# Softmax denominators of an attention kernel: applied by diagonal matmuls that also turn the probabilities, in place of a transposed reciprocal

## The chip, the cores and the metric

The kernel runs on the 8 cores of one Trainium2 chip. Each core computes two of the 16 batch items and nothing is exchanged between cores. The metric is the device time of the slowest core in microseconds (us). Engines: PE is TensorE, DVE VectorE, ACT ScalarE, POOL GpSimd, SP SyncE; PEld is TensorE's weight load.

## The reference

Three sublayers on x of 16 x 512 tokens x 128 features: half a routed feed-forward (8 experts, the top 2 of a softmax gate), causal attention, and half the feed-forward again. The change is inside the attention, which is, in float32:

```python
scores = jnp.einsum('bhqd,bhkd->bhqk', Q, K)                  # 16 heads of width 64, rotary on half of it
scores = jnp.where(causal, -jnp.inf, scores) / sqrt(DK)
attn = jax.nn.softmax(scores, axis=-1)
out = jnp.einsum('bhqk,bhkd->bhqd', attn, V)
out = out.transpose(0, 2, 1, 3).reshape(B, S, H * DK)
return jnp.einsum('bsh,dh->bsd', out, W_o)
```

The softmax divides row q of the exponentials by their sum over k, the denominator of (head, q).

## The kernel before

The heads go in pairs: 8 pairs for each of the core's 2 batch items, so 16 pairs in a row (`body`, one turn of its loop for a pair). The queries are 4 tiles of 128 rows. Query tile i sees i + 1 key tiles of 128 columns, so one head has 10 blocks of 128 x 128 and a pair 20. The tiles are worked in three units, `UNITS = [[3], [2, 0], [1]]`, of 4, 4 and 2 blocks a head.

For one pair and unit: `scores` (L496) lets TensorE write the scores into a PSUM bank, the two heads side by side on 64 rows each. `maxima` (L1073, VectorE) adds the mask and takes the negative maximum of each row; it writes the negated scores into `probs` in SBUF. `exps` (L744, ScalarE) makes exponentials of them in place and adds up each row into `den`. `turn_probs` (L510, TensorE) transposes each 128 x 128 block by `pe.transpose` against the identity into the same PSUM bank, and `copy_pt` (L756, ScalarE) copies it to `probsT`. When all three units of a pair are there, `weigh_values` (L527, TensorE) multiplies V with `probsT` into bank 7: rows are (head, value column), columns are queries.

The result is not yet divided. `invert` (VectorE, L1083 and L1086), after the last exponential of the pair, takes the reciprocals of the 8 denominators of each partition (4 tiles x 2 heads) and spreads them over 512 columns of `inv_wide`. `spread_den` (TensorE, L538) transposes `inv_wide` in 4 blocks into a shared bank, `copy_r` (ScalarE, L766) copies that to `R`, and `normalise` (VectorE, L1098) multiplies bank 7 by `R` into `OT`. `out_project` (L558) takes `OT` two pairs at a time through the output weights, as full fp32 matmuls with a stationary and a moving tile of 128 x 128.

Each engine's order is written out by hand in its own `body`; semaphores join them. In TensorE's, one pair's turn is: scores of unit 0, transposes of unit 2 of the pair before, the query projection for two pairs ahead, scores of unit 1, the key projection, `weigh_values` of the pair before, transposes of unit 0, `spread_den`, scores of unit 2, transposes of unit 1. In between, at the places "mid", "post", "end" and "late", stand extra units of work by the table `EXTRAS`: values (V), expert products (Y, three fp32r matmuls, L384 to L386), output projections (O), transposes for the layer norms (T), router logits (L). The projections are L472, L473 and L476. VectorE also rotates queries and keys (L1032, L1033), and GpSimd ends the rotation with two operations of 128 x 512 for each (L1238, L1242). The units outside the scores share banks 3 and 4 in turn, in the order that `whole_order` gives; a unit waits until the reader of its bank's last unit is done.

At the end `epilogue` keeps the clock up with 12 products of zeros (L391), finishes the last pair (`finish_attention`, L1108) and runs the last feed-forward.

Of the kernel before, what the change touches and what calls it, by code (L numbers as in the profile page):

```python
# [8 lines left out]
ALU = mybir.AluOpType  # L9
# [3 lines left out]
P = 128  # L13
# [108 lines left out]
def before(p):  # L122
    return (0, p - 1) if p else (-1, NPAIR - 1)
# [7 lines left out]
def whole_order():  # L131
    order = list(PROLOGUE)
    for b in range(B):
        for p in range(NPAIR):
            started = not b == p == 0
            sh, pn = after(p, 2)
            qk = [("Q", b + sh, pn), ("K", b + sh, pn)] if b + sh < B else []
            q, k = qk[:1], qk[1:]

            def slot(name):  # L140
                return [(kind, b + x, i) for kind, x, i in extras(p, name, b == 0, b == B - 1)]

            sh, pp = before(p)
            if started:
                order += q + slot("mid") + k + [("R", b + sh, pp)] + slot("post") + slot("end") + slot("late")
            else:
                order += slot("mid") + slot("post") + slot("end") + qk + slot("late")
    return order + [("R", B - 1, NPAIR - 1)] + [(k, B - 1, i) for k, _, i in EPILOGUE]

# [10 lines left out]

READER = {"V": "act", "R": "act", "L1": "act", "L2": "act"}

# [28 lines left out]
def build(nc, x, w_qkv, w_o, w_r, w_i, w_out, cos_q, sin_q, cos_k, sin_k, ident_d, rank_d, mask_d, out):  # L191
    outer = ExitStack()
    with outer:
# [23 lines left out]
        with ExitStack() as st:  # L217
            def asb(name, shape, dt=F32):
                return sb(name, shape, dt, st)

            def asem(name):
# [49 lines left out]
            inv_den = asb("inv_den", [P, QT, 2])  # L271
            inv_wide = asb("inv_wide", [P, QT, P])
            R = asb("R", [P, S])
            OT = asb("OT", [P, NPAIR, S])
# [46 lines left out]
                asem(n) for n in ("scores_ready", "max_done", "exp_done", "pt_ready", "pt_copied"))  # L321
            pv_ready, inv_done, wide_done, o_done = (
                asem(n) for n in ("pv_ready", "inv_done", "wide_done", "o_done"))
            O_BANK = 7
# [25 lines left out]
            def unit_bank(pair, u, a):  # L350
                return banks[:, UNIT_BANKS[unit_no(pair, u, a) % len(UNIT_BANKS)], :]

            def sums(pair, n):
# [16 lines left out]
            with nc.Block() as block:  # L370

                @block.tensor
                def _(pe):
# [139 lines left out]
                    def weigh_values(b, sh, p, start=False):  # L513
# [16 lines left out]
                        mm.then_inc(pv_ready, 1)  # L530

                    def spread_den(b, sh, p):

                        o = claim("R", b, sh, p)

                        pe.wait_ge(wide_done, pair_no(b, sh, p) + 1)
                        for i in range(QT):
                            mm = pe.transpose(o[:, i * P:(i + 1) * P], inv_wide[:, i, :], ident[:, :])  # L538
                        mm.then_inc(shared_ready, 1)

# [82 lines left out]
                    def body(b, first, last):  # L623
                        for p in range(NPAIR):
# [17 lines left out]
                            turn_probs(b, 0, p, 0)  # L642
                            if started:
                                spread_den(b, sh, pp)
                            scores(b, p, 2)
# [8 lines left out]
                    def epilogue():  # L654
                        keep_warm(claim("R", B - 1, 0, NPAIR - 1), WARM_PROBS)
                        turn_probs(B - 1, 0, NPAIR - 1, 2)
                        spread_den(B - 1, 0, NPAIR - 1)
# [13 lines left out]
                def _(act):  # L671
# [135 lines left out]
                    def body(b, first, last):  # L807
                        for p in range(NPAIR):
# [15 lines left out]
                            if started:  # L824
                                copy_r(b, sh, pp, first and p == 1)
                            run(extras(p, "post", first, last), b, first)
# [6 lines left out]
                    def epilogue():  # L833
                        copy_pt(B - 1, 0, NPAIR - 1, 2)
                        copy_r(B - 1, 0, NPAIR - 1)
# [12 lines left out]
                def _(dve):  # L848
# [228 lines left out]

                    def invert(b, sh, p):

                        k = pair_no(b, sh, p)  # L1080

                        dve.wait_ge(exp_done, unit_no(k, 2, 1) + 1)
                        dve.reciprocal(inv_den[:, :, :], den[:, p % 2, :, :]).then_inc(inv_done, 1)  # L1083

                        dve.wait_ge(inv_done, k + 1)
                        dve.tensor_copy(inv_wide[:, :, :].rearrange("p i (a d) -> p i a d", a=2),  # L1086
                                        inv_den[:, :, :].unsqueeze(3).broadcast_to([P, QT, 2, DK])).then_inc(wide_done, 1)

                    def normalise(b, sh, p, start=False):


                        dve.wait_ge(pv_ready, pair_no(b, sh, p) + 1)

                        dve.wait_ge(shared_read_act, shared.read["act"]("R", b, sh, p))
                        if p % 2 == 0 and not start:

                            dve.wait_ge(shared_ready, shared.ready("O", b, sh - 1, p // 2))
                        dve.tensor_tensor(OT[:, p, :], banks[:, O_BANK, :], R[:, :], ALU.mult).then_inc(o_done, 1)  # L1098

                    def finish_attention(b, p):  # L1100


                        dve.wait_ge(pv_ready, pair_no(b, 0, p) + 1)

                        dve.wait_ge(shared_read_act, shared.read["act"]("R", b, 0, p))
                        for half in range(2):
                            tok = slice(half * S // 2, (half + 1) * S // 2)
                            dve.tensor_tensor(OT[:, p, tok], banks[:, O_BANK, tok], R[:, tok], ALU.mult).then_inc(o_done, 1)  # L1108
                        early, late = slice(0, S // 2), slice(S // 2, S)
# [69 lines left out]
                    def body(b, first, last):  # L1179
                        for p in range(NPAIR):  # L1180
# [19 lines left out]
                            if started:  # L1200
# [22 lines left out]
                def _(pool):  # L1223
# [60 lines left out]
                    def run(units, b, closing=False):  # L1284
                        for kind, sh, i in units:
                            if closing:

                                pool.wait_ge(wide_done, B * NPAIR)
                            if kind[0] == "Y" and i % 2:
                                add_up(kind[1:], b, sh, i // 2)  # L1290
# [159 lines left out]
```

## Time and profile before

| | |
|---|---|
| Median of 3 runs | 265.1 us (264.59 to 265.69) |
| The profiled execution's own time | 264.73 us |
| Its span, slowest core (core 1) | 262.9 us |
| Spans of all cores | 258.3 to 262.9 us |
| Granted TensorE clock, mean of each core | 0.975 to 0.991 of full speed |
| Busy, share of the span | PE 92%, PEld 62%, DVE 70%, ACT 60%, POOL 48% |
| Attention with its extras, from the first scores to the last `weigh_values` | 34 to 241 us |

Busy time is the union of an engine's instructions. TensorE's are pipelined, and their ends are modelled, so that one record's own length (about 0.28 us for a block of 128 columns) is longer than the time to the next one. The pace is therefore read from the chain of waits, whose pieces are steps in time. A transpose is one record there, a full fp32 matmul two.

### The profile page before, as it was taken

Reading aid. Unit: us, or ns where it says so; the run is one execution under the profiler, and the core shown is the slowest. Engines: PE = TensorE matmul, PEld = TensorE weight load, DVE = VectorE, ACT = ScalarE, POOL = GpSimd, SP = SyncE. Lnnn points to the kernel's source line nnn. Section 1 sums busy time; section 2 is a strip of 40 time slices with the busy share of each in tenths; the row PEclk is TensorE's granted clock in tenths of the full one; section 3 lists DMA queues with packets and bytes.
Section 4 is the critical chain, followed back from the end, with each engine's and each line's share of the span. In section 5 each row is a group of like instructions: output and inputs, shape, how many; then the busy total and the mean of one; then the engine's idle time right before and its main releaser. Section 6 shows DMA issues by size and latency. Waiting matters only on the chain.

```text
span 262.9 us, 4478 instructions; the slowest of 8 cores (258.3 to 262.9 us)
## 1 busy us (share of the span) xinstructions
PE 241.5 (92%) x1429; PEld 162.8 (62%) x1429; DVE 185.2 (70%) x625; ACT 158.8 (60%) x488; POOL 125.4 (48%) x124
## 2 busy tenths in 40 slices
PE   7899987799999999989999997998999979999980
PEld 6687855366656767646575855554767646577760
DVE  2697785767996768886848389668476984641696
ACT  1355239168767465677677746676665768571733
POOL 2044357764768487817254336072452520413574
PEclk9999999799999999999999999799999999999996
DMA  5990000000000000000000000000000000000011
GB/s 97 310 324 17 0 0 1 0 2 0 1 4 0 0 2 1 1 2 0 2 0 0 1 2 1 0 2 0 0 4 0 0 0 4 0 4 0 0 40 40
DMA packets 4326, 5.69 MB, mean 22 GB/s; under 512 B 592, under 2 KB 2896, under 8 KB 4176
## 3 DMA queue, kind: packets, MB, share of 16 engines
q1 hardware_dynamic: 3744, 5.22, 6.8%
q10 hardware_dynamic: 560, 0.20, 0.3%
q8 instruction: 11, 0.18, 0.3%
q14 instruction: 11, 0.09, 0.1%
HBM read 4.89 MB, written 0.52 MB: 21 GB/s over the span
## 4 chain that ended last, share of the span: by engine, by line
PE 65%; DVE 19%; ACT 5%; issue 4%; POOL 3%; DMA 2%; SPq 0%; DVEq 0%; POOLq 0%
PE banks L496 14%; PE banks L527 11%; PE banks L510 10%; PE banks L391 6%; PE banks L558 5%; DVE probs L1073 4%; PE banks L384 3%; DVE rot L1033 3%; PE banks L472 3%; PE banks L385 3%; PE banks L386 3%; ACT probs L744 2%; DMA probsT<-in_L_ffn_Wo_dram 2%; PE banks L473 2%; PE banks L476 2%
## 5 line engine op out<-in xcount | busy, mean ns | idle before, releaser
L744 ACT ACTIVATE probs<-probs,negmax 128x512 f32<-128x512 f32 (+3 forms) x128 | 70.5, 554 | 28.4 <-DVE negmax L1073 28.3
L1073 DVE CUSTOM_DVE_ANT_0 probs<-banks,causal 128x512 f32<-128x512 f32 (+3 forms) x128 | 56.2, 486 | 36.7 <-PE banks L496 36.6
L1238 POOL TENSOR_TENSOR rot<-rot,tables 128x512 f32<-128x512 f32 x30 | 38.8, 1293 | 65.6 <-DVE rot L1033 64.4
L756 ACT ACTIVATE probsT<-banks 128x512 f32<-128x512 f32 (+3 forms) x128 | 47.6, 433 | 34.5 <-PE banks L510 34.4
L496 PE MATMUL banks<-rot 64*128 64x512 f32 (+3 forms) x256 | 48.8, 480 | 4.4 <-ACT probsT L756 4.4
L510 PEld LDWEIGHTS banks<-ident,probs 128*128 128x128 f32 x320 | 35.6, 143 | 20.9 <-issue 17.4
L510 PE MATMUL banks<-ident,probs 128*128 128x128 f32 x320 | 47.2, 284 | 0.0
L1242 POOL TENSOR_TENSOR rot<-rot 128x512 f32<-128x512 f32 x30 | 38.4, 1281 | 2.4
L527 PE MATMUL banks<-probsT,V 128*64 128x512 f32 (+3 forms) x256 | 38.0, 439 | 0.1
L496 PEld LDWEIGHTS banks<-rot 64*128 64x128 f32 x256 | 21.0, 187 | 21.3 <-issue 8.4
L527 PEld LDWEIGHTS banks<-probsT,V 128*64 128x64 f32 x256 | 17.0, 136 | 22.5 <-issue 19.6
L391 PE MATMUL banks<-zeros 128*128 128x512 f32 x93 | 25.3, 420 | 1.3 <-POOL zeros L1312 1.3
L744 ACT ACTIVATION_READ_ACCUMULATOR probs<-probs,negmax 128x1 f32 x128 | 24.3, 190 | 0.0
L1256 POOL TENSOR_TENSOR Z<-Z 128x512 f32<-128x512 f32 x8 | 10.7, 1338 | 27.3 <-DVE Z L989 25.9
L1033 DVE STREAM_SHUFFLE rot<-banks 128x512 f32<-128x512 f32 x30 | 22.1, 736 | 0.0
L391 PEld LDWEIGHTS banks<-zeros 128*128 128x128 f32 x93 | 18.4, 203 | 5.4 <-POOL zeros L1312 1.3
L1032 DVE TENSOR_TENSOR rot<-banks,tables 128x512 f32<-128x512 f32 x30 | 20.6, 688 | 1.3 <-PE banks L476 1.3
L1229 POOL TENSOR_TENSOR rstd<-var_eps,minus_half 128x4 f32<-128x4 f32 x6 | 6.1, 1019 | 20.9 <-DVE var_eps L895 20.9
L472 PE MATMUL banks<-xT_hi,W_hi 128*128 128x512 f32 x32 | 15.8, 493 | 0.0
L558 PE MATMUL banks<-WoT,OT 128*128 128x128 f32 x128 | 15.7, 276 | 0.0
L558 PEld LDWEIGHTS banks<-WoT,OT 128*128 128x128 f32 x128 | 15.1, 192 | 0.3 <-issue 0.2
L384 PE MATMUL banks<-M_hi,xT_hi 128*128 128x512 f32 x32 | 13.7, 429 | 0.5 <-DVE xT_lo L916 0.5
(100 smaller groups left out, 341.4 us busy)
## 6 DMA issues: line engine op xcount, KB each, us to landing
wn<-in_L_attn_W_qkv_dram SPq DMA_DIRECT2D x1, 1024.0 KB, 8.0
probsT<-in_L_ffn_Wi_dram SPq DMA_DIRECT2D x2, 256.0 KB, 5.1
probsT<-in_L_ffn_Wo_dram SPq DMA_DIRECT2D x2, 256.0 KB, 5.6
wn<-in_L_attn_W_qkv_dram SPq DMA_DIRECT2D x1, 512.0 KB, 10.9
WoT<-in_L_attn_W_o_dram SPq DMA_DIRECT2D x1, 512.0 KB, 11.2
tables<-in_cos_q_dram SPq DMA_DIRECT2D x1, 256.0 KB, 8.2
tables<-in_sin_q_dram SPq DMA_DIRECT2D x1, 256.0 KB, 8.5
tables<-in_cos_k_dram SPq DMA_DIRECT2D x1, 256.0 KB, 8.7
```

The costliest lines, as they stand in the source:

```text
L391: pe.matmul(o, zeros[:, 0:P], zeros[:, :], start=True, stop=True)
L472: pe.matmul(o, W_hi[:, w, cols], xT_hi[""][:, :], start=True, stop=False)
L496: mm = pe.matmul(unit_bank(pair, u, a)[:, at:at + n], rot[OWN[a], r, 0, q], rot[OWN[a], r, 2, 0:n], start=(i == UNITS[u][0]), stop=(i == U ...
L510: mm = pe.transpose(unit_bank(pair, u, a)[:, to:to + P], probs[:, a, at:at + P], ident[:, :])
L527: mm = pe.matmul(banks[a * DK:(a + 1) * DK, O_BANK, j * P:S], V[:, j, hd * DK:(hd + 1) * DK], probsT[:, a, j, j * P:S], start=(j == 0), st ...
L558: mm = pe.matmul(o[:, i * P:(i + 1) * P], OT[:, p, i * P:(i + 1) * P], WoT[:, p, :], start=(p == pairs[0] and (i == 0 or last and i == QT ...
L744: ex = act.activation(probs[:, a, cols], probs[:, a, cols], ACT.Exp, scale=-1.0, bias=negmax[:, a, i:i + 1], accum_out=den[:, p % 2, i, a: ...
L756: cp = act.activation(probsT[:, a, 0:i + 1, i * P:(i + 1) * P], of.rearrange("p (j c) -> p j c", c=P), ACT.Copy)
L1033: dve.stream_shuffle(rot[:, r, n + 1, :], o, mask=swap).then_inc(shared_read_dve, 1)
L1073: mx = dve.tensor_tensor_reduce(probs[:, a, cols], unit_bank(pair, u, a)[:, at:at + (i + 1) * P], causal[:, S - (i + 1) * P:S], -1.0, 3e38 ...
L1238: pool.tensor_tensor(rot[:, r, n + 1, :], rot[:, r, n + 1, :], tables[:, n + 1, :], ALU.mult).then_inc(sin_done, 1)
L1242: pool.tensor_tensor(rot[:, r, n, :], rot[:, r, n, :], rot[:, r, n + 1, :], ALU.add).then_inc(qk_sum, 1)
```

## The change

`spread_den`, `copy_r`, `normalise`, `inv_wide` and `R` are gone, and R is gone from the order of the shared banks. For each unit VectorE now writes a diagonal matrix per (tile, head) with the reciprocals on its diagonal (`diag`), and `turn_probs` is a normal fp32 matmul of the block with that diagonal: stationary `probs`, moving `diag`, the same 128 x 128 sizes. `copy_o` (ScalarE) copies bank 7 to `OT` in the place of `copy_r`; in the last pair VectorE copies it in two halves. `turn_probs` waits for `diag_done`, so for VectorE, and no longer for the exponentials directly, and for both heads at once. In VectorE's order `invert` is now called three times in a pair: for unit 0 and unit 1 behind `maxima` of unit 1, with the key rotation between them, and for unit 2 behind the "end" extras.

```diff
-                order += q + slot("mid") + k + [("R", b + sh, pp)] + slot("post") + slot("end") + slot("late")
+                order += q + slot("mid") + k + slot("post") + slot("end") + slot("late")
...
+            diag = asb("diag", [P, QT, 2, P])
...
+                        pe.wait_ge(diag_done, diags(pair, u))
                         for a in heads:
-                            pe.wait_ge(exp_done, unit_no(pair, u, a) + 1)
...
-                                    mm = pe.transpose(unit_bank(pair, u, a)[:, to:to + P], probs[:, a, at:at + P], ident[:, :])
+                                    mm = pe.matmul(unit_bank(pair, u, a)[:, to:to + P], probs[:, a, at:at + P],
+                                                   diag[:, i, a, :], start=True, stop=True)
...
-                    def copy_r(b, sh, p, start=False):
-                        o = bank_of("R", b, sh, p)
-                        if not start:
-                            act.wait_ge(o_done, pair_no(b, sh, p))
-                        act.activation(R[:, :], o, ACT.Copy).then_inc(shared_read_act, 1)
+                    def copy_o(b, sh, p, start=False):
+                        act.wait_ge(pv_ready, pair_no(b, sh, p) + 1)
+                        if p % 2 == 0 and not start:
+                            act.wait_ge(shared_ready, shared.ready("O", b, sh - 1, p // 2))
+                        act.activation(OT[:, p, :], banks[:, O_BANK, :], ACT.Copy).then_inc(o_done, 1)
...
+                    def invert(b, sh, p, u):
+                        n = pair_no(b, sh, p)
+                        of = slice(UNITS[u][-1], UNITS[u][0] + 1, 2)
+                        dve.wait_ge(exp_done, unit_no(n, u, 1) + 1)
+                        dve.reciprocal(inv_den[:, of, :], den[:, p % 2, of, :]).then_inc(inv_done, 1)
+                        dve.wait_ge(inv_done, diags(n, u))
+                        by_tile = [P, len(UNITS[u]), 2, P]
+                        dve.tensor_tensor(diag[:, of, :, :], ident[:, :].unsqueeze(1).unsqueeze(1).broadcast_to(by_tile),
+                                          inv_den[:, of, :].unsqueeze(3).broadcast_to(by_tile), ALU.mult
+                                          ).then_inc(diag_done, 1)
...
                             maxima(b, p, 1)
+                            invert(b, 0, p, 0)
                             if started and more:
                                 rotate(b, nsh, pn, 2)
+                            invert(b, 0, p, 1)
...
-                            if started:
-                                normalise(b, sh, pp, first)
                             run(extras(p, "end", first, last), b)
+                            invert(b, 0, p, 2)
                             own(b, p, "e", first, last)
-                            invert(b, 0, p)
...
-                        keep_warm(claim("R", B - 1, 0, NPAIR - 1), WARM_PROBS)
+                        keep_warm(claim("O", B - 1, 0, NPAIR // 2 - 1), WARM_PROBS)
```

## Rows read from the trace of the kernel before

**Rows 1.** the page's busy times; columns: busy time, share of the span, instructions.

```profile
PE 241.5 (92%) x1429; PEld 162.8 (62%) x1429; DVE 185.2 (70%) x625; ACT 158.8 (60%) x488; POOL 125.4 (48%) x124
```

**Rows 2.** TensorE's chain of waits, 50 to 130: start us, us, what, matmul records.

```profile
99.09 0.87 PE banks L510 x8
...
118.62 2.31 PE banks L527 x16
120.93 1.02 PE banks L510 x8
121.95 0.44 PE banks L538 x4
122.39 0.63 PE banks L496 x4
...
124.04 1.79 PE banks L558 x16
125.83 1.06 PE banks L496 x4
...
127.47 0.23 PE banks L472
```

**Rows 3.** groups by form: line, engine, shapes, records | busy us, mean ns | idle before.

```profile
L510 PE MATMUL banks<-ident,probs 128*128 128x128 f32 x320 | 47.2, 284 | 0.0
...
L1098 DVE TENSOR_TENSOR OT<-banks,R 128x512 f32<-128x512 f32 x15 | 10.3, 684 | 0.0
L766 ACT ACTIVATE R<-banks 128x512 f32<-128x512 f32 x16 | 9.7, 604 | 0.0
...
L538 PE MATMUL banks<-ident,inv_wide 128*128 128x128 f32 x64 | 9.6, 273 | 0.0
...
L1086 DVE COPY inv_wide<-inv_den 128x512 f32<-128x512 f32 x16 | 7.3, 457 | 0.5
...
L1083 DVE RECIPROCAL inv_den<-den 128x8 f32<-128x8 f32 x16 | 3.2, 198 | 3.8 <-ACT probs L744 3.8
...
L936 DVE TENSOR_TENSOR ge<-ge,rank_table 128x256 f32<-128x256 f32 x4 | 1.7, 422 | 0.0
```

**Rows 4.** busy time by stretches of the span, all engines, granted clock behind them.

```profile
130.10:142.10 12.00, 11.98 (x74) 7.51 (x75) 7.31 (x26) 9.35 (x28) 5.15 (x5) 1.00 0.00 0
...
165.50:169.00 3.50, 3.50 (x12) 1.88 (x11) 2.60 (x6) 2.06 (x5) 0.00 (x0) 0.55 0.00 0
```

**Rows 5.** who TensorE waited for: us in total, times, longest us.

```profile
PE banks L496 <- ACT probsT L756: 4.4, 7, 1.5
PE banks L404 <- ACT V L734: 1.9, 1, 1.9
```

**Rows 6.** the chain, 164 to 169: scores and transposes behind a wait.

```profile
165.58 1.70 PE banks L496 x4
167.28 1.04 PE banks L510 x4
```

**Rows 7.** timeline, 70 to 73: start us, us, engine, line, operation.

```profile
70.17 1.28 POOL L1238 TENSOR_TENSOR rot<-rot,tables 128x512 f32<-128x512 f32 x1
70.17 1.32 DVE L961 TENSOR_TENSOR taken<-rank,rank_table 128x32 f32<-128x32 f32 x1
```

**Rows 8.** timeline of one pair's second third, the same columns.

```profile
137.73 1.13 PE L496 MATMUL banks<-rot 64*128 64x512 f32 x4
...
142.79 0.69 DVE L1032 TENSOR_TENSOR rot<-banks,tables 128x512 f32<-128x512 f32 x1
...
143.03 1.28 POOL L1242 TENSOR_TENSOR rot<-rot 128x512 f32<-128x512 f32 x1
...
144.11 0.19 ACT L744 ACTIVATION_READ_ACCUMULATOR probs<-probs,negmax 128x1 f32 x1
...
144.34 1.09 PE L510 MATMUL banks<-ident,probs 128*128 128x128 f32 x8
144.39 1.28 POOL L1238 TENSOR_TENSOR rot<-rot,tables 128x512 f32<-128x512 f32 x1
```

More of the change, by code:

```diff
@@ L141, in slot @@
                 return [(kind, b + x, i) for kind, x, i in extras(p, name, b == 0, b == B - 1)]
-            sh, pp = before(p)
             if started:
-                order += q + slot("mid") + k + [("R", b + sh, pp)] + slot("post") + slot("end") + slot("late")
+                order += q + slot("mid") + k + slot("post") + slot("end") + slot("late")
             else:
                 order += slot("mid") + slot("post") + slot("end") + qk + slot("late")
-    return order + [("R", B - 1, NPAIR - 1)] + [(k, B - 1, i) for k, _, i in EPILOGUE]
+    return order + [(k, B - 1, i) for k, _, i in EPILOGUE]
 class Counts:
@@ L157, in __call__ @@
         return self.at[(kind, b + shift, index)] - less
-READER = {"V": "act", "R": "act", "L1": "act", "L2": "act"}
+READER = {"V": "act", "L1": "act", "L2": "act"}
 def reader_of(unit):
@@ L271, in build @@
             inv_den = asb("inv_den", [P, QT, 2])
-            inv_wide = asb("inv_wide", [P, QT, P])
-            R = asb("R", [P, S])
+            diag = asb("diag", [P, QT, 2, P])
             OT = asb("OT", [P, NPAIR, S])
@@ L321, in build @@
                 asem(n) for n in ("scores_ready", "max_done", "exp_done", "pt_ready", "pt_copied"))
-            pv_ready, inv_done, wide_done, o_done = (
-                asem(n) for n in ("pv_ready", "inv_done", "wide_done", "o_done"))
+            pv_ready, inv_done, diag_done, o_done = (
+                asem(n) for n in ("pv_ready", "inv_done", "diag_done", "o_done"))
             O_BANK = 7
@@ L351, in unit_bank, with diags @@
                 return banks[:, UNIT_BANKS[unit_no(pair, u, a) % len(UNIT_BANKS)], :]
+            def diags(pair, u):
+                return pair * 3 + u + 1
             def sums(pair, n):
@@ L530, in weigh_values @@
                         mm.then_inc(pv_ready, 1)
[L532 to L539, printed above, removed]
                     def out_project(b, sh, part):
@@ L642, in body @@
                             turn_probs(b, 0, p, 0)
-                            if started:
-                                spread_den(b, sh, pp)
                             scores(b, p, 2)
@@ L654, in epilogue @@
                     def epilogue():
-                        keep_warm(claim("R", B - 1, 0, NPAIR - 1), WARM_PROBS)
+                        keep_warm(claim("O", B - 1, 0, NPAIR // 2 - 1), WARM_PROBS)
                         turn_probs(B - 1, 0, NPAIR - 1, 2)
-                        spread_den(B - 1, 0, NPAIR - 1)
                         weigh_values(B - 1, 0, NPAIR - 1)
@@ L824, in body @@
                             if started:
-                                copy_r(b, sh, pp, first and p == 1)
+                                copy_o(b, sh, pp, first)
                             run(extras(p, "post", first, last), b, first)
@@ L834, in epilogue @@
                         copy_pt(B - 1, 0, NPAIR - 1, 2)
-                        copy_r(B - 1, 0, NPAIR - 1)
                         act.wait_ge(summed, tiles("Y2", B - 2, 0, TAIL_TILES[0], less=1))
@@ L1076, in maxima @@
                             mx.then_inc(max_done, 1)
[L1078 to L1098, printed above, removed]
+                    def invert(b, sh, p, u):
[8 more added lines that the diff above has]
+                                          ).then_inc(diag_done, 1)
@@ L1100, in finish_attention @@
                     def finish_attention(b, p):
                         dve.wait_ge(pv_ready, pair_no(b, 0, p) + 1)
-                        dve.wait_ge(shared_read_act, shared.read["act"]("R", b, 0, p))
                         for half in range(2):
                             tok = slice(half * S // 2, (half + 1) * S // 2)
-                            dve.tensor_tensor(OT[:, p, tok], banks[:, O_BANK, tok], R[:, tok], ALU.mult).then_inc(o_done, 1)
+                            dve.tensor_copy(OT[:, p, tok], banks[:, O_BANK, tok]).then_inc(o_done, 1)
@@ L1199, in body @@
                             run(extras(p, "post", first, last), b)
-                            if started:
-                                normalise(b, sh, pp, first)
                             run(extras(p, "end", first, last), b)
+                            invert(b, 0, p, 2)
                             own(b, p, "e", first, last)
-                            invert(b, 0, p)
                             if not started:
@@ L1286, in run @@
                             if closing:
-                                pool.wait_ge(wide_done, B * NPAIR)
+                                pool.wait_ge(diag_done, diags(B * NPAIR - 1, 2))
                             if kind[0] == "Y" and i % 2:
```

## The prediction, made before the changed kernel was run

> **What bounds the kernel now.** The page's busy times come first: TensorE is busy 241.5 of 262.9 us, VectorE 185.2 [rows 1]. Ends of matmuls are modelled, so that share alone does not prove a bound, and I look at a stretch: from 130.1 to 142.1 us TensorE is busy 11.98 of 12.00 us at a granted clock of 1.00 (2.4 GHz), VectorE 7.31, ScalarE 9.35, GpSimd 5.15 [rows 4]. Then the chain of waits, whose pieces are steps in time: between 118.6 and 127.7 us piece follows piece on TensorE with no other engine between them [rows 2]. The waits that TensorE really had are few: 4.4 us for ScalarE's copies in 7 places, and one of 1.9 us [rows 5]. So inside the attention what TensorE takes longer, the kernel takes longer.
>
> **The product against the transpose.** In the chain 8 transposes take 0.87 us when they follow fp32r work and 1.02 behind `weigh_values`, 4 in the shared bank 0.44 [rows 2]: 0.109 each, and 0.15 once for a change from the split array. 16 records of `out_project` take 1.79 us [rows 2]; these are 8 full fp32 matmuls with stationary and moving tiles of 128 x 128, what `turn_probs` now issues, so 0.224 each. The difference is 0.115 a block. The 320 transposes [rows 3] thus add 320 x 0.115 = 36.8 us. Bounds: if the weight load or the issue hid all of the second record the difference would be 0; if the leading 0.15 also doubled in each of the 4 bursts of a pair it would be 64 x 0.15 = 9.6 us more. I take the `out_project` row, the same shapes and types.
>
> The row shows 0.224 against 0.109, a factor of 2.05. The Trainium skill (TensorE: Matmul & The Clock Gate, Terms) says that fp32 transpose mode is 4x faster than fp32 without it. By that a product would cost 0.436 and the 320 would add 320 x 0.327 = 105 us. The row disagrees, and the measurement decides.
>
> **What goes on TensorE.** `spread_den`: 64 transposes [rows 3], 4 in 0.44 us [rows 2], all on the chain: 16 x 0.44 = 7.0 us. Net on TensorE 36.8 - 7.0 = +29.8 us, 1.86 a pair.
>
> **ScalarE.** The copy of bank 7 to `OT` is 128 x 512 from PSUM as the copy of R was, 0.604 us [rows 3], at the same place in its order: nothing. It waits for `weigh_values`, which ends before the transposes of unit 0 begin, so before the copies that stand in front of it. It lies beside TensorE; if that cover went it could cost 0.6 a pair, but it also frees bank 7 sooner than `normalise` did.
>
> **VectorE.** Gone a pair: `normalise` 0.684, the wide copy 0.457, one reciprocal 0.198 [rows 3], 1.34 us. New: three reciprocals, 0.6, and products of 256, 512 and 256 columns. The trace has no such product into a diagonal; the nearest two-input SBUF one takes 0.422 for 256 columns [rows 3], and 512 from PSUM 0.684. So 0.42 + 0.68 + 0.42 + 0.6 = 2.12, +0.8 a pair, +12.5 in all. VectorE stays at some 198 us in a kernel of 295: no bound by its sum. But TensorE now waits for it, and these products have a cost that the sum does not hold. A VectorE product of 32 columns, both inputs in SBUF, begins with a GpSimd operation at 70.17 and ends with it, after 1.32 us [rows 7]; a product eight times wider has a mean of 0.422 [rows 3]. It waited until GpSimd's operation was over. Each of the 48 new products can meet the same. The Trainium skill (SBUF — State Buffer, SBUF: two separate sides) has this as an exclusive lock: a VectorE operation with two SBUF inputs and a GpSimd one that reads SBUF shut each other out for a whole instruction. The trace agrees with 1.32 us.
>
> Where do they meet? I walk one pair with its scores at 137.73 as time 0 [rows 8]. Key rotation on VectorE at 5.06, GpSimd's second query operation 5.30 to 6.58, last exponential of unit 1 at 6.57, transposes of unit 0 at 6.61. After the change 4 products of unit 2 put everything behind them back by 0.46. The inverse of unit 0 stands where the key rotation began, at 5.5; its reciprocal ends at 5.7; GpSimd holds from 5.76 to 7.04, so the diagonal is there at about 7.4, and TensorE wants it at 7.07: 0.3 us of waiting. The key rotation follows; in the trace GpSimd took over from it 1.60 after its start [rows 8], so now at about 9.0, just before the product of unit 1 is issued behind its reciprocal; that waits 1.28 and takes 0.68, done at about 10.7. TensorE: 8 products from 7.4, 1.94 with the lead, and the scores of unit 2, 0.63 [rows 2], so 10.0: 0.7 us of waiting unless a unit of "post" (3 x 0.23 [rows 2] and more) lies between, which it does in 6 of the 13 pairs that have rotations behind the first. Together 13 x 0.3 + 7 x 0.7 = 8.8 us. `maxima` of unit 2 gets late by it too, and behind it exponentials, copies and the next pair's scores; where "late" has units, that hides it. Bounds: 0 (GpSimd's second operation lets the product go first) and one whole operation twice a pair, 13 x 2 x 1.28 = 33 us. I take 6, nearer to the walk, since the meetings are near ties.
>
> **The first pair** is not paced by TensorE but by a line over VectorE and GpSimd (rotations, low weights, layer norm). There the 16 blocks, 1.8 us, lie in TensorE's gaps, but the two inverses (1.5 us of VectorE work) and about one wait of 1.28 stand in that line: +2.8 in place of 1.8.
>
> **What is absorbed.** The 1.9 us wait at 163 to 165 us [rows 5] goes when TensorE comes over 2 us later. Behind it the clock stood at 0.55 of full from 165.5 to 169 [rows 4], the lower of its levels (1.2 GHz) most of that time: scores took 1.70 for 1.06 and transposes 1.04 for 0.44 + 0.15 [rows 6, 2], 1.1 us, with the projections behind them an estimated 1.4; that goes too. What TensorE did before it fell was to stand in that wait. Of the 4.4 us for ScalarE [rows 5] I count 1.7. In all 5.0; between 0 and 1.9 + 1.4 + 4.4 = 7.7.
>
> **The tail.** The last unit 2 costs 4 x 0.115 more and waits for a diagonal, but 12 products of zeros stand in front of it and `spread_den` (0.44) goes: nothing. The shared banks lose a unit per pair, so each is claimed later: nothing, at best some tenths.
>
> **The sum.** 29.8 + 6 + 1 (first pair) - 5 = +31.8. Against the profiled execution's 264.7 this is 296.5; the median of the runs is 0.4 above it. I say 296.
>
> **The rivals.**
> (a) All slack of TensorE takes the products and VectorE's diagonals are never late: 29.8 - 7.7 = +22, 287. For it: VectorE is idle for 4.7 of 12 us [rows 4]. Against: the order of VectorE puts the product of unit 1 behind a rotation.
> (b) VectorE and GpSimd set the pace: two whole GpSimd operations a pair on the path, +29.8 + 33 - 5 + 1 = 323; half of it 307. For it: the walk of [rows 8]. Against: of VectorE's waits for the lock, most would have to fall on a moment when TensorE has nothing queued.
> (c) A product costs four transposes: place, every burst of `turn_probs`; 105 - 7 = +98, 363. `out_project`, the same sizes in the same kernel, costs 2.05 [rows 2]. This is the skill's factor.
> (d) Not slower: the product costs TensorE what the transpose did. Place: each block's weight load of `probs`. Both are loads of 128 columns, and if this load, not the pass of the moving tile, paced the transposes (0.109) and a diagonal's second record lay beside it, the 36.8 us would be nothing and the 7.0 of `spread_den` a gain: about 258. It decides at a product below 0.131 us (0.109 plus 7.0 / 320). Against: `out_project`'s records also load 128 columns each, and take 0.224.
> (e) The change does not do what it says, say the product runs in one pass: as (d).
>
> **Chances.** Forecast (290 to 303) 0.62; (a) with what lies between 0.17; (b) 0.15; (c) 0.01; (d) and (e) 0.05. Range 285 to 309: it leaves out (c), (d), (e) and the far end of (b). Measurement tells about 0.5% (1.3 us) from no change; slower by more 0.95, within 0.01, faster 0.04.
>
> **What would show it.** In the groups: L510's matmul records doubled to 640 and L538 gone, chain pieces of 8 products near 1.8 to 1.95 us; if they stand at 1.0, (d). TensorE's waits for VectorE's diagonal, new, some 6 us with single waits under 1.3; above 15 us is (b). The diagonal products' mean, by form: 0.42 and 0.69 if free, over 1 us if the lock holds them. The stretch at reduced clock in the second batch item gone. Wrong would be any result under 280.

## The result and the profile after

The changed kernel takes 299.4 us (median of 4 runs, 297.3 to 300.0) against 265.1: 1.128 times as long, 95% interval 1.122 to 1.134. It is slower by 34 us; the prediction said 296, with 285 to 309 as range. Executions fall into a fast state and a slow one, in which one die's cores show a lower granted clock, and every median, ratio and interval here is of fast ones.

The page of the changed kernel, its span and its busy times:

```profile
span 298.2 us, 4995 instructions; the slowest of 8 cores (292.3 to 298.2 us)
...
PE 276.8 (93%) x1685; PEld 199.4 (67%) x1685; DVE 201.7 (68%) x674; ACT 162.6 (55%) x487; POOL 134.3 (45%) x124
```

TensorE is busy 35.3 us more than in [rows 1], which is what the span grew by. VectorE gained 16.5; its share went from 70 to 68%. Its chain of waits in an ordinary turn (start us, us, what, matmul records), beside [rows 2]:

```profile
110.27 1.98 PE banks L512 x16
112.25 0.63 PE banks L498 x4
...
113.77 1.78 PE banks L512 x16
...
116.26 1.78 PE banks L552 x16
118.04 1.06 PE banks L498 x4
119.10 1.09 PE banks L512 x8
```

The 16 records for 8 blocks take 1.98 us behind the value product and 1.78 otherwise, where 8 transposes took 1.02 and 0.87; the 4 blocks of unit 2 take 1.09, where a burst of 4 transposes took 0.44 and its lead of 0.15. A turn thus gains 0.96 + 0.91 + 0.50 = 2.37 us, and 16 records of products cost just what 16 records of `out_project` do. The 0.44 of `spread_den` is gone. The groups by form (busy us, mean ns | idle before), beside [rows 3]:

```profile
L512 PE MATMUL banks<-diag,probs 128*128 128x128 f32 x640 | 88.7, 290 | 2.8 <-DVE diag L1078 2.8
...
L1218 POOL TENSOR_TENSOR rot<-rot,tables 128x512 f32<-128x512 f32 x30 | 44.6, 1487 | 79.8 <-DVE rot L1023 79.6
...
L1078 DVE TENSOR_TENSOR diag<-ident,inv_den 128x256 f32<-128x256 f32 x32 | 16.6, 518 | 1.1
...
L1078 DVE TENSOR_TENSOR diag<-ident,inv_den 128x512 f32<-128x512 f32 x16 | 11.5, 720 | 0.6
```

The product records doubled to 640. VectorE's diagonals have means of 518 and 720 ns, where the shortest ones take 424 and 691. Only 5 of the 48 took over a fifth longer than that, so few of them wait for GpSimd. GpSimd waits for them more often: its first rotation step had a mean of 1293 ns on the page of before and has 1487 here, 13 of the 30 taking over a tenth longer than the shortest, where before 1 did. Who TensorE waited for (us in total, times, longest), beside [rows 5]:

```profile
PE banks L498 <- ACT probsT L747: 3.3, 3, 2.0
PE banks L512 <- DVE diag L1078: 2.8, 3, 1.7
...
PE banks L406 <- ACT V L725: 1.5, 1, 1.5
```

Three waits for diagonals, 2.8 us: two in the first pair and one of 0.17 in turn 2. By that view the diagonals look cheap; the experiments say what they cost.

The best view of where the time went is made of the timeline: the distance from one pair's value product (its first record) to the next pair's, on the core of each kernel whose clock stayed highest. 16 pairs make 15 turns. "To first" is from the first scores to the first value product; behind the last one every kernel here took 24.3 to 24.5 us to its end. The labels are those of the experiments below.

```
turn                        to first    1     2     3     4     5     6     7     8     9    10    11    12    13    14    15
before                        19.8   12.0  11.7  14.4  13.0  11.9  11.5  12.0  13.7  14.1  11.1  11.5  12.4  10.7  11.0  10.6
after                         24.2   14.0  15.5  16.3  14.9  14.2  13.5  13.8  15.6  15.3  12.1  13.5  14.4  11.8  12.7  12.5
e1 product alone              20.4   14.4  13.6  16.7  15.3  13.0  13.9  14.3  16.0  14.1  12.5  13.9  14.8  11.3  13.1  12.9
e3 no wait for diagonals      24.6   14.0  15.5  16.3  14.9  14.2  13.5  13.8  15.6  15.3  12.1  13.5  14.4  12.0  12.7  12.5
e4 no diagonals at all        20.4   14.0  13.1  16.3  14.9  12.4  13.5  13.8  15.6  14.1  12.1  13.5  14.4  10.9  12.7  12.5
e5 removal alone              19.5   11.9  11.5  14.3  12.8  11.9  11.4  11.9  13.6  14.1  11.0  11.4  12.3  10.3  10.8  10.5
e6 gates later                24.8   14.0  13.4  16.3  14.9  14.2  13.5  13.8  15.6  15.3  12.1  13.5  14.4  10.9  12.7  12.5
e7 without the lock           24.5   14.0  13.8  16.3  14.9  13.7  13.5  13.8  15.6  14.8  12.1  13.5  14.4  11.3  12.7  12.5
e8 gates and inverse later    23.2   14.0  13.1  16.3  14.9  14.2  13.5  13.8  15.6  17.6  12.1  13.5  14.4  10.9  12.7  12.5
```

Eleven of the turns of after are those of a kernel without any diagonals, to 0.1 us. The diagonals cost in the first pair and in turns 2, 5, 9 and 13. In turn 2 on core 6, the slowest, the chain of the changed kernel leaves TensorE:

```profile
75.41 0.09 DVE inv_den L1074
75.53 1.55 DVE diag L1078
77.07 0.54 DVE rot L1022
...
78.42 0.69 DVE diag L1078
...
79.21 1.08 DVE rank L945
...
80.60 1.10 DVE chosen L958
...
83.45 1.09 ACT probs L735 x4
...
85.22 2.08 PE banks L498 x4
```

VectorE makes the inverse and the diagonal of unit 0, rotates the keys, makes the diagonal of unit 1 (0.69) and works out the router's gates; only then come the maxima of unit 2, the exponentials, the copies and, at 85.22, TensorE's next scores. The diagonal at 75.53 took 1.55 us for 0.42, and two gate steps of 32 columns took 1.08 and 1.10. The timeline of the same stretch shows what they stood behind:

```profile
75.51 1.28 POOL L1222 TENSOR_TENSOR rot<-rot 128x512 f32<-128x512 f32 x1
75.53 1.55 DVE L1078 TENSOR_TENSOR diag<-ident,inv_den 128x256 f32<-128x256 f32 x1
...
78.42 0.69 DVE L1078 TENSOR_TENSOR diag<-ident,inv_den 128x512 f32<-128x512 f32 x1
...
78.47 1.77 POOL L1218 TENSOR_TENSOR rot<-rot,tables 128x512 f32<-128x512 f32 x1 [1.68 <-DVE rot L1023]
...
79.13 1.16 DVE L945 TENSOR_TENSOR rank<-row,col 128x32 f32<-128x32 f32 x1
...
80.32 1.33 POOL L1222 TENSOR_TENSOR rot<-rot 128x512 f32<-128x512 f32 x1
...
80.55 1.15 DVE L958 TENSOR_TENSOR chosen<-expo,taken 128x32 f32<-128x32 f32 x1
81.73 1.30 POOL L1287 TENSOR_TENSOR W_lo<-wn,W_hi 128x512 fp32r<-128x512 f32 x1
81.80 1.27 DVE L963 TENSOR_TENSOR gate<-chosen,inv_total 128x32 f32<-128x32 f32 x1
```

Each slow one began while an operation of GpSimd was on and ended with it or, the diagonal, 0.3 us after it. A third gate step, `gate`, stood for 1.27 us too, which the chain shows mostly as issue. The diagonal of unit 1 came first and was not held; GpSimd's step that began 0.05 us behind it, at 78.47, took 1.77 us. TensorE stood 2.0 us before 85.22. That wait and the time behind it on core 6, in stretches (us, busy time and count for PE, PEld, DVE, ACT, POOL, then the granted clock):

```profile
83.20:85.20 2.00, 0.00 (x0) 0.01 (x1) 1.15 (x7) 1.75 (x7) 0.00 (x0) 0.98 0.00 0
85.20:89.00 3.80, 3.78 (x13) 2.30 (x14) 2.51 (x6) 0.81 (x3) 2.37 (x3) 0.56 0.00 0
```

and the same place on core 0 of the same execution:

```profile
81.70:83.20 1.50, 0.01 (x1) 0.00 (x0) 0.68 (x5) 1.21 (x5) 0.00 (x0) 1.00 0.00 0
83.20:87.00 3.80, 3.24 (x17) 2.01 (x19) 3.25 (x9) 2.34 (x8) 1.91 (x2) 1.00 0.00 0
```

On core 6 the clock stood at 0.56 of full after the wait, between its levels of 2.4 and 1.2 GHz and mostly at the lower; on core 0, after the same wait (2.05 us long, for 2.02 on core 6), at 1.00. The scores behind it took 2.08 us on core 6 and 1.13 on core 0. This costs core 6 about 1.5 us in turn 2 (17.0 for 15.5), 1.6 in turn 5, and about 1.9 in the first pair (26.1 for 24.2). The kernel before had such losses too: 1.7 in the first pair on cores 1 and 5 (21.5 for 19.8; granted clock 0.60 from 50 to 54 us on core 1) and 1.6 in turn 9 on six of the eight cores (15.7 for 14.1). The spans of the cores go from 292.3 to 298.2, and the metric takes the slowest.

### The profile page after: what moved, and what is told of

The parts are those of the page before. It is cut to its first block, busy times and chain, and to the rows that moved or that the text cites. A ratio compares the mean times of both kernels' runs of the same rounds, so it can differ in the third digit from the quotient of the medians.

```text
span 298.2 us, 4995 instructions; the slowest of 8 cores (292.3 to 298.2 us)
## 1 busy us (share of the span) xinstructions
PE 276.8 (93%) x1685; PEld 199.4 (67%) x1685; DVE 201.7 (68%) x674; ACT 162.6 (55%) x487; POOL 134.3 (45%) x124
## 4 chain that ended last, share of the span: by engine, by line
PE 72%; DVE 18%; ACT 4%; issue 3%; DMA 2%; SPq 0%; DVEq 0%
PE banks L512 22%; PE banks L498 12%; PE banks L530 9%; PE banks L393 5%; PE banks L552 5%; DVE probs L1063 3%; PE banks L386 3%; PE banks L474 3%; PE banks L388 3%; PE banks L387 3%; ACT probs L735 2%; DVE rot L1023 2%; DVE diag L1078 2%; DMA probsT<-in_L_ffn_Wo_dram 2%; PE banks L475 2%
## 5 line engine op out<-in xcount | busy, mean ns | idle before, releaser
L512 PEld LDWEIGHTS banks<-diag,probs 128*128 128x128 f32 x640 | 80.1, 199 | 23.4 <-issue 17.9
L512 PE MATMUL banks<-diag,probs 128*128 128x128 f32 x640 | 88.7, 290 | 2.8 <-DVE diag L1078 2.8
L747 ACT ACTIVATE probsT<-banks 128x512 f32<-128x512 f32 (+3 forms) x128 | 51.2, 433 | 63.6 <-PE banks L512 62.7
L1218 POOL TENSOR_TENSOR rot<-rot,tables 128x512 f32<-128x512 f32 x30 | 44.6, 1487 | 79.8 <-DVE rot L1023 79.6
L1222 POOL TENSOR_TENSOR rot<-rot 128x512 f32<-128x512 f32 x30 | 41.2, 1373 | 2.3
L1078 DVE TENSOR_TENSOR diag<-ident,inv_den 128x256 f32<-128x256 f32 (+1 forms) x48 | 28.1, 585 | 1.7
L393 PE MATMUL banks<-zeros 128*128 128x512 f32 x93 | 25.9, 427 | 1.3 <-POOL zeros L1292 1.3
L1236 POOL TENSOR_TENSOR Z<-Z 128x512 f32<-128x512 f32 x8 | 10.7, 1338 | 33.6 <-DVE Z L979 32.2
L1074 DVE RECIPROCAL inv_den<-den 128x2 f32<-128x2 f32 (+1 forms) x48 | 7.8, 163 | 20.3 <-ACT probs L735 20.3
L552 PE MATMUL banks<-WoT,OT 128*128 128x128 f32 x128 | 15.7, 276 | 0.0
L474 PE MATMUL banks<-xT_hi,W_hi 128*128 128x512 f32 x32 | 15.5, 485 | 0.0
## 6 DMA issues: line engine op xcount, KB each, us to landing
WoT<-in_L_attn_W_o_dram SPq DMA_DIRECT2D x1, 512.0 KB, 10.7
```

Source lines behind the costliest of these rows:

```text
L393: pe.matmul(o, zeros[:, 0:P], zeros[:, :], start=True, stop=True)
L512: mm = pe.matmul(unit_bank(pair, u, a)[:, to:to + P], probs[:, a, at:at + P], diag[:, i, a, :], start=True, stop=True)
L552: mm = pe.matmul(o[:, i * P:(i + 1) * P], OT[:, p, i * P:(i + 1) * P], WoT[:, p, :], start=(p == pairs[0] and (i == 0 or last and i == QT ...
L747: cp = act.activation(probsT[:, a, 0:i + 1, i * P:(i + 1) * P], of.rearrange("p (j c) -> p j c", c=P), ACT.Copy)
L1078: dve.tensor_tensor(diag[:, of, :, :], ident[:, :].unsqueeze(1).unsqueeze(1).broadcast_to(by_tile), inv_den[:, of, :].unsqueeze(3).broadca ...
L1218: pool.tensor_tensor(rot[:, r, n + 1, :], rot[:, r, n + 1, :], tables[:, n + 1, :], ALU.mult).then_inc(sin_done, 1)
```

## The experiments

### e1: the product alone

```diff
 # the kernel before
-    mm = pe.transpose(unit_bank(pair, u, a)[:, to:to + P], probs[:, a, at:at + P], ident[:, :])
+    mm = pe.matmul(unit_bank(pair, u, a)[:, to:to + P], probs[:, a, at:at + P], ident[:, :], start=True, stop=True)
```

> The kernel before with one edit: each of the 320 block transposes of the probabilities is a full fp32 matmul with the identity; the transposed reciprocal, R and the waits stay. If the product is the cause, TensorE's chain gains 320 x 0.115 = 36.8 us, of which about 5 are absorbed in waits that go: 265 + 32 = 297, somewhat above 295. If the lateness of VectorE's diagonals carries a large part of the loss, this kernel has none of it and stays at or under 280. If a product costs what a transpose does: 265.

Measured: 292.3 us, ratio 1.105 (1.098 to 1.112), so +27. Its chain:

```profile
103.13 1.98 PE banks L510 x16
105.11 0.44 PE banks L538 x4
...
107.08 1.78 PE banks L510 x16
...
109.57 1.78 PE banks L558 x16
```

The price of a burst is the one that the prediction took from `out_project`, and ten of the 15 turns grow by 2.2 to 2.5 us, about the whole of it. The other five grow by 1.9, 1.1, 0, 1.5 and 0.6, and the first pair by 0.6. At 2.40 a turn 36.0 us went on TensorE in the turns and some 28.6 on the time; 7.4 were taken in by waits that were there. No core of this kernel has the loss at reduced clock in the first pair or in turn 9, 1.7 and 1.6 us, which the slower cores of before had, and so the time grew by less than the table's 29.2. VectorE's work is that of before, so it is no cause of this loss. The expectation of 297 was 5 too high: it had counted 5 as absorbed, and about 10 were.

### e2: transposes that wait for diagonals

```diff
 # the changed kernel
-    mm = pe.matmul(unit_bank(pair, u, a)[:, to:to + P], probs[:, a, at:at + P],
-                   diag[:, i, a, :], start=True, stop=True)
+    mm = pe.transpose(unit_bank(pair, u, a)[:, to:to + P], probs[:, a, at:at + P], ident[:, :])
```

> The changed kernel with one edit: the block matmul is a transpose against the identity again, still behind the wait for the diagonals, which VectorE still makes. It leaves the division by the denominators out. If the product is the cause: 299.4 - 36.8 = 263, plus 2 to 6 for waits for diagonals that the longer products had hidden, so 264 to 269. If VectorE's work and waits carry the loss: above 285.

Measured: 281.8 us, ratio 1.064 (1.059 to 1.069), outside both lines of the expectation: taking the products out gives back 17.5 of their 37 us. Its waits of TensorE:

```profile
PE banks L498 <- ACT probsT L746: 11.4, 19, 3.5
...
PE banks L512 <- DVE diag L1077: 2.8, 4, 0.9
```

For ScalarE's copies it now waits 11.4 us in 19 places, against 4.4 in 7 before; for the diagonals themselves 2.8, as in after. Turns 2, 5 and 9 take 18.0, 15.3 and 16.8 us on core 4, the slowest, where they took 11.7, 11.9 and 14.1 on before's best. The granted clock, a mean of 0.94 to 0.96 on the 8 cores after these waits, is part of that. So the theory that the product is nearly all of the loss fell here. The diagonals delay something that reaches TensorE by another way than the wait for them.

### e3: no wait for the diagonals, and e4: no diagonals

```diff
 # the changed kernel; e3
-    pe.wait_ge(diag_done, diags(pair, u))
     for a in heads:
+        pe.wait_ge(exp_done, unit_no(pair, u, a) + 1)
...
-                   diag[:, i, a, :], start=True, stop=True)
+                   ident[:, :], start=True, stop=True)
 # e4, on top of e3: the three calls of invert() are gone, and GpSimd's one wait
 # for the last diagonal is a wait for the last exponential
```

> The changed kernel with the product against the identity, behind the exponentials and not behind the diagonals; VectorE still makes the diagonals, nobody reads them. It leaves the division out. TensorE's waits for the diagonals were 2.8 to 3.2 us in 3 places, so my theory says 296 to 298. If these waits also bring the clock down and delay what follows, 290 to 294.

> As the one before, and VectorE makes no reciprocals and no diagonals either (2.1 us less a pair). It leaves the division out. Theory: VectorE's work shows only in the first pair and where the router's gates are worked out on VectorE (the turn that was 1.9 us over TensorE's sum), so 293 to 295. If VectorE's work or the lock with GpSimd is in every pair: under 288.

Measured: e3 299.4 us (1.128, 1.123 to 1.134), e4 284.9 us (1.074, 1.069 to 1.080). e3 lies above both lines of its expectation: without the wait no turn changes by more than 0.2, and the first pair's 24.6 lies between the 24.2 and 24.8 of after's faster cores. Without VectorE's work 14.5 us go, and e4 is 8 us below the 293 to 295 of my theory. The table has 10.7 of them: 4.2 in the first pair, 2.4, 1.8, 1.2 and 1.1 in turns 2, 5, 9 and 13. What is left, 3.8, fits the reduced clock on the slower cores: in after the slowest is 5.9 us behind the fastest, and 5.0 of that are the longer first pair and turns 2 and 5; in e4, with clocks of 0.992 or more on all cores, it is 1.8. Turn 2 in e4:

```profile
77.60 0.23 PE banks L386
77.83 0.23 PE banks L387
78.06 0.23 PE banks L388
78.30 0.12 issue
78.41 1.13 PE banks L498 x4
```

Expert products, then 0.12 of issue, then the next scores at 78.41: the two microseconds of TensorE's wait are gone. What makes these turns special is in the table `VECTOR`: in them VectorE has the gates of the router or a layer norm (gates in pair 2 and, in the second batch item, in pair 5; norms in pairs 5 and 1), and the first pair has a norm too. The diagonals stand in front of them in VectorE's order and the maxima of unit 2 behind. The first pair has a second cause. There the inverse of unit 1 has to wait for its exponentials, and the norm statistics behind it wait with it; VectorE's timeline in after, core 0:

```profile
40.23 0.43 DVE L1078 TENSOR_TENSOR diag<-ident,inv_den 128x256 f32<-128x256 f32 x1
45.39 0.18 DVE L1074 RECIPROCAL inv_den<-den 128x4 f32<-128x4 f32 x1 [4.74 <-ACT probs L735]
45.61 0.69 DVE L1078 TENSOR_TENSOR diag<-ident,inv_den 128x512 f32<-128x512 f32 x1
46.22 0.87 DVE L875 BATCH_NORM_STATS2 stats<-X 128x6 f32<-128x128 f32 x4
```

VectorE stands idle for 4.74 us, and the statistics begin 11.3 us behind the first scores, where in e4 they begin 5.1 behind them. In the other turns VectorE has slack, and its 2 us more are free. The total came where the rival put it that had the cost in every pair, below 288, and not at my 293 to 295; but the table rules that rival out, since eleven turns are unchanged. My theory had the first pair and the gates right, left out the turns with norms, and put the size too small.

### e5: the removal alone

```diff
 # e4 with the products put back to transposes
-    mm = pe.matmul(unit_bank(pair, u, a)[:, to:to + P], probs[:, a, at:at + P], ident[:, :], start=True, stop=True)
+    mm = pe.transpose(unit_bank(pair, u, a)[:, to:to + P], probs[:, a, at:at + P], ident[:, :])
```

> The kernel before without the transposed reciprocal: no inverse, no wide copy, none of its transposes, no R; ScalarE copies the value result. It leaves the division out. TensorE's chain loses 16 x 0.44 = 7.0 us: 258. A rival: other lines of work (VectorE's norms and gates) pace the turns already, then 261 to 263. Another: VectorE's 1.3 us less a pair count too, then below 256.

Measured: 261.3 us, ratio 0.984 (0.978 to 0.990): 4.3 us less than before, not 7.0. The total lies in the range of the first rival, but norms and gates stand in a few turns only, and the gain is missing in nearly all: a turn falls by 0.1 where 0.44 went from TensorE. On the best cores the table has 2.2 of the 4.3; the rest fits the first pair at reduced clock, 21.5 on before's slowest core and 19.5 on every core here. Its wait for ScalarE's copies:

```profile
PE banks L498 <- ACT probsT L747: 7.9, 21, 1.2
```

From 4.4 us in 7 places [rows 5] to 7.9 in 21. So I read it that ScalarE's copies of the last unit stood just behind TensorE in the kernel before, and that a shorter TensorE meets them; no run moved the copies alone. Between e1 and e4 the same removal gives 0.43 in every ordinary turn and 7.4 us in all: behind the longer products nothing waits.

### e6: gates later, e8: gates and inverse later, e10: the first pair's order

```diff
 # the changed kernel; e6, in the table VECTOR
-    (2, 'b'): [('P1', 1)],
+    (2, 'e'): [('P1', 1)],
-    (5, 'b'): [('P2', -1), ('S', 1)],
-    (5, 'e'): [('A', 1)],
+    (5, 'b'): [('S', 1)],
+    (5, 'e'): [('P2', -1), ('A', 1)],
 # e8, on top of e6; e10 does this in the first pair alone
-    invert(b, 0, p, 1)
     own(b, p, "b", first, last)
     own(b, p, "c", first, last)
     own(b, p, "d", first, last)
+    invert(b, 0, p, 1)
```

> The changed kernel, and VectorE works out the router's gates after the maxima of unit 2 (place e) and not before them (place b), in pairs 2 and 5. Nothing is added or taken away. If VectorE's line before the maxima of unit 2 is what the diagonals made too long, the turn with the first gates (15.48 us, 13.11 without diagonals) falls by 2 and the one with the second (11.81 against 10.91) by 0.9, and the clock no longer falls behind the first: 294 to 297. If it is the sum of VectorE's work, wherever it stands: 299.

> As the kernel with the gates later, and the inverse and diagonals of unit 1 stand behind VectorE's norm statistics of the turn and no longer in front of them. TensorE wants them 3 us later than VectorE can have them, so the norms win what the diagonals give up: first pair shorter by 1 to 2 us, the turn with the norm of the second half by up to 1.9: 291 to 295. If TensorE then waits for the diagonals of unit 1 instead: no gain over the kernel with the gates later, or slower.

> The changed kernel with the gates later, and in the first pair alone the inverse of unit 1 behind the norm statistics. From the first scores to the first value product it took 24.8 us with the gates later and 23.2 where both were moved: so 1.6 less than 295.3, 293.5 to 294. If that line is not paced by the norm: 295.

Measured: e6 295.1 us (1.112, 1.104 to 1.120). Turns 2 and 13 fall from 15.5 and 11.8 to 13.4 and 10.9, as expected. Nothing was taken away, only VectorE's order changed, so it is the place of the work and not its sum. e8 295.6 (1.114, 1.103 to 1.124), so no gain over e6, the expectation's second line: the first pair is 1.6 shorter, but turn 9 grows by 2.4, since there the norm stands in front of the inverse and TensorE does wait for diagonals:

```profile
PE banks L512 <- DVE diag L1078: 6.6, 5, 2.4
```

In five places, against three. e10 295.4 (1.111, 1.106 to 1.115): on its best core 23.2 in the first pair, for 24.8 on e6's best and 24.2 on two others of e6. The statistics begin 5.6 us behind the first scores there, for 11.3. So the line is there, but a gain doesn't come out in the time, which goes from 293.8 to 296.2 between the runs; this one is not settled.

### e7: the same work without the lock

```diff
 # e3; nobody reads diag
-    by_tile = [P, len(UNITS[u]), 2, P]
-    dve.tensor_tensor(diag[:, of, :, :], ident[:, :].unsqueeze(1).unsqueeze(1).broadcast_to(by_tile),
-                      inv_den[:, of, :].unsqueeze(3).broadcast_to(by_tile), ALU.mult
-                      ).then_inc(diag_done, 1)
+    flat_diag = diag[:, :, :, :].rearrange("p i a c -> p (i a c)")
+    at, cols = [(768, 256), (0, 512), (512, 256)][u]
+    dve.stream_shuffle(flat_diag[:, at:at + cols], causal[:, 0:cols], mask=list(range(32))).then_inc(diag_done, 1)
```

> The kernel without waits for diagonals (299.2), with each diagonal product of VectorE (two SBUF inputs) put in as a one-input shuffle of the same number of columns, which takes about the same time (0.39 and 0.74 for 0.42 and 0.69) and does not meet GpSimd's operations. It leaves the division out. If the mutual exclusion with GpSimd is most of the 14.4 us that the diagonals cost: 288 to 292. If it is VectorE's own time: 297 to 299.

Measured: 293.0 us (1.104, 1.098 to 1.111), 6.4 less than e3, between the two lines of the expectation: both causes have a large part. Its groups by form:

```profile
L1219 POOL TENSOR_TENSOR rot<-rot,tables 128x512 f32<-128x512 f32 x30 | 38.7, 1290 | 83.4 <-DVE rot L1024 83.2
...
L1080 DVE STREAM_SHUFFLE diag<-causal 128x256 f32<-128x256 f32 x32 | 14.1, 441 | 0.0
...
L1080 DVE STREAM_SHUFFLE diag<-causal 128x512 f32<-128x512 f32 x16 | 11.7, 731 | 0.0
```

VectorE's operations take the same time or a little more than unblocked products, and GpSimd's rotation step is back at 1290 ns from 1489 in e3. Turns 2, 5, 9 and 13 are shorter by 1.7, 0.5, 0.5 and 0.7 on the best cores, 3.4 in all. The first pair is not. On the slowest cores more goes: turns 2 and 5 take 13.8 and 13.7 us here, where they took 17.0 and 15.8 in after, so the reduced clock behind the waits goes there too. Of the 14.5 us that the diagonals cost, some 6 are thus exclusion between VectorE and GpSimd, with what it does to the clock, and some 8 are the rest of VectorE's line: its own time in the four turns and about 4 in the first pair, where it also stands 3.5 us for the exponentials of unit 1. Of these 4, e8 and e10 give back 1.6 by order alone; the rest is not divided between standing and working.

### e9: fp32r products

```diff
 # the changed kernel
-            probs = asb("probs", [P, 2, PROB_COLS])
+            raw = asb("raw", [P, 2, PROB_COLS])
+            probs = asb("probs", [P, 2, PROB_COLS], F32R)
...
-            diag = asb("diag", [P, QT, 2, P])
+            diag = asb("diag", [P, QT, 2, P], F32R)
 # maxima() writes raw, the exponentials read raw and write probs
```

> The changed kernel with the probabilities and the diagonals as fp32r tiles, so that each block is one record and not two; the negated scores go to a tile of their own. It has all the waits and all of VectorE's work. If a product costs 0.11 us like a transpose, it comes to what the transposes that wait took, 282, since VectorE's line then has no longer products to hide behind. If the fp32r product costs as much as the fp32 one: 299. Under 265 only if the waits were an artefact of the transposes.

Measured: 290.4 us (1.098, 1.090 to 1.105). Its chain and, from its page, the granted clock in 40 slices:

```profile
161.87 0.61 PE banks L513 x4
...
164.75 0.39 PE banks L513 x4
...
184.24 2.01 PE banks L499 x4
```

```profile
PEclk9999975998966999965999999786899995999997
```

Four fp32r products take 0.39 us, less than four transposes (0.44). So a product that costs TensorE nothing extra is to be had, and the kernel is still 25 us slower than before: VectorE's line is no longer covered by products, as in e2, TensorE waits 11.0 us for ScalarE's copies in 19 places, and its granted clock has means of 0.90 to 0.93 on the 8 cores; at 184.24 four score records take 2.01 us for 1.06. I had expected 282, where e2 was; it had clocks of 0.94 to 0.96. That the clock makes the 8 us between the two is likely and not shown.

No version with diagonals came below the kernel before, and e5, which did, leaves the division out.

## Why the prediction was right in its range and uneven in its terms

- **What bounds it.** TensorE: right for ten of the 15 turns, which in e1 grow by the product's whole cost. Turns 2, 5, 9, 10 and 13 and the first pair take part of it in waits that were there; all of these but turn 10 are where the diagonals cost time. [rows 4], on which I leaned, is an ordinary stretch and doesn't show these.
- **A product costs 0.224, a transpose 0.109.** Right: 1.78 us for 8, and 2.40 a turn in e1 for the 2.30 predicted. The factor is 2. The Trainium skill (TensorE: Matmul & The Clock Gate, Terms) has fp32 transpose mode 4 times as fast; the runs differ, and they decide for 2.
- **`spread_den`, 7.0 us.** Right behind the products (e1 to e4, 7.4), wrong alone (e5, 4.3).
- **ScalarE's copy for nothing.** Right; no turn shows it.
- **VectorE's diagonals, 6 + 1 us.** The step that failed, in mechanism and size. I walked one ordinary pair and found TensorE waiting for diagonals 0.3 and 0.7 us a pair. In no ordinary turn is there such a wait, and e3 shows the wait itself to cost nothing. The walk's last step also has a slip: 9.0 + 1.28 + 0.68 is 10.96 and not 10.7, so by its own terms the second wait would be 1.0 and the two together 10.9 us, not 8.8. The walk took GpSimd's next operation always to be there first; the mean of the 256-column product, 518 for 424 ns, with 4 of 32 held, shows that this is the exception, and it is more often GpSimd that stands (1487 for 1293). What the walk left out is the maxima of unit 2, which stand behind the diagonals in VectorE's order and reach TensorE by exponentials and copies; they are late only where the router or a norm stands there as well. It also left out that an inverse waits for exponentials in VectorE's order and holds up what stands behind it, as in the first pair. Cost 14.5, not 7. In the first pair, which was given 2.8 us for product and diagonals together, e4 has 0.6 over before and the diagonals add about 4.
- **The lock.** Real, as [rows 7] have it; worth 6.4 us in e7, but by delaying maxima and not by delaying diagonals. The Trainium skill (SBUF — State Buffer, SBUF: two separate sides) has whichever of the two starts first holding the shared ports for its whole instruction. The trace agrees both ways: the diagonal at 75.53 took 1.55 us, 0.02 behind a start of GpSimd, and GpSimd's step at 78.47 took 1.77, 0.05 behind a start of a diagonal.
- **Absorbed, 5 us.** Too small, also as its upper bound of 7.7. In e1 7.4 went in the turns alone, 27.2 came out of 36.8.
- **The clock.** I expected the stretch at reduced clock in the second batch item to go. It did. The one in the first pair stayed, 1.9 us on the slowest core for 1.7, which the prediction had not seen; new ones came in turns 2 and 5 of the slowest cores, 3.1 us, for which it had no term.
- **The sum.** Along before, e5, e4, e3: -4.3 + 24.1 + 14.5 = +34.3. Predicted were -7.0, +31.8 and +7.0. The shares depend on the order of the steps: along before, e1, e4, e3 they are +27.2 for the product, -7.4 for the removal and +14.5. Either way the product was put too high, by 7.7 or 4.6, and the diagonals too low by 7.5. That these errors cancel is luck, and by it the total missed by 3 us only. (The sum itself is 296.9, not 296, with the 0.4 by which the median lies higher.)

## What to carry to other kernels

A scale folded into a transpose turns a one-record operation into a full fp32 matmul of two; price it from a matmul of the same shape in the same trace. When work is put into an engine's order, ask for the instruction queued behind it in the turns where that engine has the most to do, not only for who waits for its result, and whether the new work brings a wait of its own in front of that instruction: a view of waits that names the new semaphore showed 3 us where the work cost 14. A cover counts too: the same diagonals cost 14 us behind long products and 20 (e5 to e2, with the wait for them) behind short ones, the granted clock included in both.

## What the runs showed of the hardware

- An fp32 block product against a diagonal or identity of 128 columns: 0.223 us each in a row; a transpose 0.109; an fp32r product 0.098. Which of weight load and moving pass sets the last two was not tried.
- VectorE's product of two SBUF inputs and GpSimd's operations shut each other out in both directions: single VectorE products of 256 columns took up to 1.55 us for 0.42, and GpSimd's first rotation step up to 1.77 us, with a mean of 1487 ns for 1293. Few VectorE products were held (5 of 48) and many GpSimd steps (13 of 30). A one-input shuffle of the same size did neither.
- After the same wait of TensorE in the same execution (2.02 and 2.05 us), the granted clock of the next 3.8 us was 0.56 on one core and 1.00 on another.
